# A vision block with routed experts on one core: identity products on TensorE, earlier row numbers, another order of turns

**Profiler page.** One profiled execution on the slowest core, in us unless ns is written; L12 is line 12 of the kernel. 1 busy time (PEld: TensorE's weight loads), 2 busy tenths in 40 slices (PEclk: granted clock), 3 DMA queues, 4 the chain that ended last, 5 costly groups with the idle time before them and its releaser, 6 DMA issues. The chain is left out here.

```text
span 1672.3 us, 24384 instructions
## 1 busy us (share of the span) xinstructions
PE 1485.2 (89%) x8815; PEld 715.1 (43%) x8815; DVE 1186.4 (71%) x1906; ACT 687.6 (41%) x828; POOL 480.5 (29%) x447
## 2 busy tenths in 40 slices
PE   4569999999999999998999999999999996089972
PEld 2234444445444444454444444444444443066651
DVE  4867788886887888768878887777556764057762
ACT  1124444444444444444444444444444443044441
POOL 4712222101023343010244420105200000747776
PEclk9999999999999999999999999999999998599996
DMA  8100000200000002000000000000000000245540
GB/s 312 51 1 1 1 1 1 52 1 1 26 7 10 10 11 68 1 1 26 5 7 7 8 11 1 1 26 19 10 1 1 1 1 26 60 109 143 142 109 1
DMA packets 35122, 53.13 MB, mean 32 GB/s; under 512 B 9391, under 2 KB 28360, under 8 KB 33468
## 3 DMA queue, kind: packets, MB, share of 16 engines
q1 hardware_dynamic: 26128, 42.79, 8.7%
q0 software_dynamic: 8640, 8.77, 1.7%
q10 hardware_dynamic: 236, 0.01, 0.0%
HBM read 27.81 MB, written 28.15 MB: 33 GB/s over the span
## 5 line engine op out<-in xcount | busy, mean ns | idle before, releaser
L1030 ACT ACTIVATE p<-ps_sa 128x1024 f32<-128x1024 f32 x512 | 524.4, 1024 | 662.1 <-PE ps_sa L845 659.6
L1296 DVE TENSOR_REDUCE mx<-ps_sa 128x2 f32<-128x1024 f32 x512 | 621.6, 1222 | 242.5 <-PE ps_sa L655 226.7
L764 PE MATMUL ps_o<-p,xn 128*64 128x512 f32 x2048 | 553.2, 619 | 0.5 <-ACT oT L982 0.3
L837 PE MATMUL ps_sa<-q,xT 64*128 64x512 f32 x1024 | 253.0, 490 | 7.8 <-ACT p L1030 6.6
L528 POOL DMA_INDIRECT slots_x<-xw,put_at x128 | 129.4, 1011 | 429.6 <-DVE put_at L1670 237.5
L655 PE MATMUL ps_sa<-xT,q 64*128 64x512 f32 x1024 | 214.6, 415 | 13.9 <-DVE mx L1296 11.1
L837 PEld LDWEIGHTS ps_sa<-q,xT 64*128 64x128 f32 x1024 | 95.9, 184 | 278.7 <-ACT p L1030 246.3
L845 PE MATMUL ps_sa<-q,xT 64*128 64x512 f32 x1024 | 206.5, 399 | 0.0
L839 PE MATMUL ps_sa<-q,xT 64*128 64x512 f32 x1024 | 203.4, 393 | 0.0
L764 PEld LDWEIGHTS ps_o<-p,xn 128*64 128x64 f32 x2048 | 101.7, 135 | 184.7 <-issue 175.6
L603 POOL DMA_INDIRECT out<-p,add_at x142 | 143.1, 1007 | 62.4 <-issue 39.0
(11 more groups left out here) (229 smaller groups left out, 1288.4 us busy)
## 6 DMA issues: line engine op xcount, KB each, us to landing
slots_x<-h SPq DMA_DIRECT2D x16, 650.0 KB, 8.5
h<-in_experts SPq DMA_DIRECT2D x72, 130.0 KB
xm<-slots_x SPq DMA_DIRECT2D x72, 130.0 KB
xh<-in_x SPq DMA_DIRECT2D x8, 528.0 KB, 6.1
xc<-in_x SPq DMA_DIRECT2D x8, 512.0 KB, 8.1
out<-h SPq DMA_DIRECT2D x4, 1024.0 KB, 3.8
out<-p,add_at POOLq DMA_INDIRECT x142
slots_x<-xw,put_at POOLq DMA_INDIRECT x128, 2.2
```

What stands on the lines that cost most here:

```text
L764: mm = pe.matmul(ps_o[D * i:D * (i + 1), :], xn[:, t // G % 2, 2 * j + i, :], p32[:, j % R32, i * 512:(i + 1) * 512], start=(j == 0), stop ...
L837: pe.matmul(ps_s[:, 2 * (j % SB) + half, :], xT[rows, x, 0, keys], q1[rows, t % 3, :], start=True, stop=False)
L1030: act.activation(p32[:, j % R32, :], ps_s[:, 2 * (j % SB):2 * (j % SB) + 2, :], ACT.Exp, scale=SCALE).then_inc(p_ready, 1)
L1296: dve.tensor_reduce(mx[:, a % QT, 2 * (a // QT):2 * (a // QT) + 2], a_pair(base + p), AX.X, ALU.max).then_inc(a_used, 2)
```

**Starting point.**

- time, median of 3 runs: 1673.57 us (1672.85 to 1674.43)
- the profiled execution: its time, its span: 1674.08 us, 1672.3 us
- TensorE busy over the span: 1485.2 us (89%)
- VectorE, ScalarE, GpSimd busy: 1186.4, 687.6, 480.5 us
- last attention product ends: 1403.9 us
- LayerNorm's wait on TensorE, before line 704: 5.0 us, until 1410.7 us
- last image's puts, first to last issue: 1421.0 to 1460.8 us, 1.28 us apart
- last put landed: 1463.0 us
- TensorE's longest wait, before line 886, for the first rows: 49.0 us, until 1467.0 us
- adds to the output (line 603): 142, from 1481.2 to 1667.3 us

**Computes.**

```python
h = tok(x)                                   # (4, 4096, 64): per-pixel 3x3 filter
h = h + attention(layernorm(h))              # one head, softmax over all tokens of the image
t = layernorm(h).reshape(T, 64)              # T = 16384
probs = softmax(t @ gate_w + gate_b)
idx, prb = argmax(probs), max(probs)         # one expert of 8 for each token
pos = rank of the token within its expert;  kept = pos < C        # C = ceil(1.25 T / 8)
buf[idx, pos] = t                            # dropped where pos >= C
ybuf = relu(buf @ w1 + b1) @ w2 + b2         # 64 -> 256 -> 64
y = nan_to_num(ybuf[idx, pos] * prb * kept)
out = h + y
```

**Patch.** TensorE multiplies the identity by itself in two waits: 16 times while LayerNorm of the last tokens runs, and 38 and 10 times around the landing of the last puts. The sync engine reads the row numbers of the first five chunks before it waits for the puts. In TensorE's and ScalarE's order, `turn_in(k + 1)` and its copy move behind `hidden(k)` and its activation, so that chunk 0's first product no longer follows chunk 1's turn.

```diff
-            def load_rows(k):
-                for i in range(2):
-                    t = 2 * k + i
-                    at = sp.value_load(tile_at[0:1, 0, t:t + 1], min_val=0, max_val=E * CAP)
+            def row_places(k):
+                return [sp.value_load(tile_at[0:1, 0, t:t + 1], min_val=0, max_val=E * CAP) for t in (2 * k, 2 * k + 1)]
+
+            def load_rows(k, places):
+                for i, at in enumerate(places):
                     sp.dma_start(xm[:, k % XR, 2 * i:2 * i + 2, :],
                                  slots_x[bass.ds(at, TILE), :].rearrange("(p a) d -> p a d", p=P)).then_inc(xm_in[k % XR], 16)
...
             for k in range(XR):
                 load_weights(k)
+            ahead = [row_places(k) for k in range(XR)]
             for q in range(KT):
                 sp.wait_ge(put_done[q], 16 * QN * B)
...
-                load_rows(k)
+                load_rows(k, ahead[k] if k < XR else row_places(k))
...
+            def keep_busy(n):
+                for _ in range(n):
+                    pe.matmul(ps_s[:, 0, 0:P], ident[:], ident[:], start=True, stop=True)
...
                 project(B * G - 1)
+                keep_busy(16)
                 pe.wait_ge(h_ready, B * G)
...
+            for q in range(KT - 1):
+                pe.wait_ge(put_done[q], 16 * QN * B)
+            keep_busy(38)
+            pe.wait_ge(put_done[KT - 1], 16 * QN * B)
+            keep_busy(10)
             turn_in(0)
             for k in range(CHUNKS):
-                if k + 1 < CHUNKS:
-                    turn_in(k + 1)
                 hidden(k)
                 if k >= 1:
                     turn_out(k - 1)
+                if k + 1 < CHUNKS:
+                    turn_in(k + 1)
                 result(k)
             turn_out(CHUNKS - 1)
...
             take_xm(0)
             for k in range(CHUNKS):
-                if k + 1 < CHUNKS:
-                    take_xm(k + 1)
                 act.wait_ge(hid_full, 4 * (k + 1))
...
                 ins.then_inc(hid_a, 1)
+                if k + 1 < CHUNKS:
+                    take_xm(k + 1)
                 act.wait_ge(yT_full, k + 1)
```

**Outcome.** The edit hardly moved the run time (-0.3%).

With the change the kernel took 1668.26 us (median of 10 runs, 1666.57 to 1670.23), against 1673.34 us before (10 runs, 1671.82 to 1675.95): ratio 0.997, 95% interval 0.9962 to 0.9978, faster by 5.1 us. The profiled execution took 1668.44 us, its span is 1666.6 us. In the new kernel's lines 761 is the identity product, 894 the turn of the rows, 904 the first product, 923 the turn back, 605 the add.

A forecast was written before the change was run, and what follows sets the result against it. GpSimd's adds, one per 1.28 us from the first add, set the end, so the time moves with that add. 1673.6 - 1.2 (LayerNorm's tail) - 3.0 (start of the experts) = 1669.4 us; range 1666.8 to 1672.5.

The forecast's parts named there:

- LayerNorm's tail: TensorE's wait during the last tokens' LayerNorm: sixteen identity products fit in 5.0 us and keep the clock up, saving 1.2 us.
- the start of the experts: From the puts to GpSimd's first add: earlier rows, warmer clock and new order save 2.6 to 4.4 us, taken as 3.0.
- The identity's price: TensorE's identity products in both waits: about 0.27 us each, taken from a row of four products lasting 1.10 us.
- the 4.4 named for a cheaper identity: Before the experts' first add: 4.4 us saved instead of 2.6 if identity products cost less than assumed.
- the rows' earlier landing: Start of the experts: with row numbers fetched ahead, the first rows land about 1.4 us sooner, near 1465.6 us.
- The adds, taken as unchanged: GpSimd's 142 adds to the kernel's end: one per 1.28 us, so the time moves by what the first add moves.
- The way to slower: Experts' chunks: a late turn holds back the previous result; 5.3 us against 5.13 loses 6 us, net 1675.5; slower 0.07.

**Why the prediction came out as it did.**

Forecast were 1669.4 us and a gain of 4.2; measured were 1668.26 us and a gain of 5.1, inside the range of 1666.8 to 1672.5. The main cause is the one forecast: GpSimd adds rows to the output at a nearly fixed pace from its first add to the end of the kernel, never idle for over 0.32 us between two adds, and the change brings that first add forward. From attention's last copy to the first add the kernel took 77.3 and 77.7 us in two profiles before the change, and 72.2 and 72.5 with it: 5.1 us less on the mean. The adds behind it took 1.3 us longer on the mean, so from attention's last copy to the end the profiles gained 3.9 us. That the medians gained 5.1 says little beside it, as their interval, 3.7 to 6.4 us, holds both numbers. Three steps toward the number missed, and that the forecast gain of 4.2 lies near both is luck, as the misses (0.5 us less in LayerNorm's tail, 1.4 more at the start of the experts, 1.3 given back by the adds) cancel.

- **LayerNorm's tail, forecast at 1.2 us saved.** It gave 0.86 us in one profile and 0.56 in another. The sixteen identity products kept the clock up for the two products right behind them (1.12 to 0.66 us and 1.00 to 0.59), but in the first profile the clock fell again near 1411.4 us, ahead of the count products, which kept their half-clock 0.57 us a line, and in the second it fell during the second product already, which took 0.90 us. The term was mis-sized by taking part of a saving that the clock didn't leave.
- **The identity's price, forecast at 0.27 us from another product's row.** At full clock it is 0.22 us (65 records, two to a product, in 7.26 us), at half clock 0.43 (31 records in 6.63 us), where the forecast took double its 0.27. The 48 products before the experts took 12.65 and 12.94 us in two profiles, and in the first ended 0.36 us before the first rows' turn; the forecast gave them 15.1 us and had them end after the rows, near 1467.8 us, from where it reckoned on as if from 1467.5. The start of the experts gave 4.3 to 4.6 us (first put to first add 60.3 and 60.6, then 56.0 twice), not the 3.0 taken, and near the 4.4 named for a cheaper identity. Of it 1.1 us is the rows' earlier landing (forecast 1.4), the rest the 7.4 us from the rows' turn to VectorE's first operation on them instead of 10.7 (forecast 7.5).
- **The adds, taken as unchanged,** one per 1.28 us. They were longer in both profiles with the change: 187.3 and 185.9 us from first to last against 185.1 and 185.5. All three profiles with the new order lie between 185.9 and 187.3, all four comparable ones with the old order between 185.1 and 185.5. The idle time between the adds is the same in all eight profiles, 42.8 or 42.9 us, so the adds themselves grew: with the new order 35 to 42 of the 142 lasted over 1.02 us, with the old 26 to 32. Every one of these started while VectorE was in one of six operations and ended 0.81 to 0.87 us after it. Most met one of two operations that read two tensors from SBUF: 32 and 22 in the two profiles with the change, 18 and 20 before it. So in these profiles more adds meet VectorE's operations with the new order; by what steps the order does that was not traced. VectorE's three fast operations met only 8 and 7 of the adds with the change. With these three written in a slower form the adds took 183.6 us in the one profile and the kernel 1666.66 us, which is not clear of noise against the change, and still 22 adds lasted over 1.02 us, 12 of them in the rewritten operations.

The way to slower, a chunk of 5.3 us once a late turn holds back a result, didn't come: early chunks follow each other on TensorE in about 4.0 us (the turns of chunks 2 and 3 start at 1469.49 and 1473.47 us), below the 5.1 us of GpSimd's four adds.

Which part pays? The identity products alone took 1670.40 us against 1672.68 (ratio 0.9983, interval 0.9973 to 0.9992), and saved 2.0 to 2.3 us up to the first add. Early row numbers and the new order without them saved 2.3 to 2.6 us up to the first add in the profile, but the times showed no gain clear of noise (1671.19 us, ratio 1.000). Together they saved 5.1 up to the first add, a little more than the sum: a warm TensorE with late rows waits 1.08 us for chunk 1's rows ahead of its first product, and early rows at half clock meet a turn of 1.97 us and a product of 2.08. With the old order put back and the rest kept the kernel took 1670.28 us (ratio 0.9984, interval 0.9974 to 0.9993). From the first put to the first add it took 57.6 us, with the whole change 56.0 in both profiles: about 0.8 us more because the identity products ended later, and 0.9 by the order. What the order is worth in the time stays open.

Of the 5.7 us between the two first profiles' spans, 2.8 were gone before attention ended. That is of the size that chance gives: the kernel before, run again unedited, ended attention 2.4 us sooner than in its own first profile.

**What to carry to other kernels.**

Where one engine works at a fixed pace from its first instruction to the end, what counts is the time of that first instruction and the length of its own instructions, so sum the path up to the first and look at what the others meet. Identity products can keep TensorE's clock up through a wait, but price them from a row of their own form, and let them end before the data come with a margin, as their length moved by over 1 us between runs. Split a profile into stretches and repeat the unedited kernel before giving a difference to the change.

**What the runs showed of the hardware.**

The granted clock rose from its lower level (1.2 GHz) to its upper (2.4 GHz) at different times after the same products began: about 3.1 us in the first profile of the change, 4.2 in the second, 5.6 in two others and 6.1 us with the old order. The 48 products lasted 12.65, 12.94, 13.60, 13.64 and 13.89 us accordingly. The Trainium skill, "TensorE: Matmul & The Clock Gate", Part 1, says that the lower clock is the default and that activity releases it; the trace agrees, as the clock stood at 0.50 while TensorE waited for the puts and at 1.00 once the products had run for a while.

GpSimd's issue of an indirect transfer lasts 0.98 us undisturbed and up to 1.23 us beside VectorE's work. What lengthens it is the VectorE operation that is running when it starts (timeline of the kernel after; line 605 is the add):

```profile
1490.72 0.42 DVE L1725 SCALAR_TENSOR_TENSOR p<-p,att 128x256 f32<-128x256 f32 x1
1490.87 1.12 POOL L605 DMA_INDIRECT out<-p,add_at  x1 [0.31 <-issue]
...
1492.19 0.43 DVE L1730 TENSOR_TENSOR p<-p,xm 128x256 f32<-128x256 f32 x1
...
1492.30 1.17 POOL L605 DMA_INDIRECT out<-p,add_at  x1 [0.30 <-issue]
```

Both adds end 0.85 us after the operation does (1491.14 and 1492.62). Over the eight profiles all 254 adds of over 1.02 us follow this pattern within 0.81 to 0.87 us, while none of the more than 270 adds that started in one of the two operations which read PSUM was long. VectorE's fast operations stretch as well, from 0.29 us to a mean of 0.35 in one line:

```profile
L1724 DVE TENSOR_SCALAR att<-p 128x256 f32<-128x256 f32 x35 | 12.1, 345 | 1.2
L1726 DVE TENSOR_SCALAR att<-p 128x256 f32<-128x256 f32 x35 | 10.9, 311 | 1.2
L1728 DVE TENSOR_SCALAR lg<-p 128x256 int32<-128x256 f32 x35 | 10.2, 292 | 0.0
```

These are groups of the kernel after, from 1474 to 1660 us (busy us, mean ns, idle before). The Trainium skill, "SBUF — State Buffer", section "Who interferes with whom", says that VectorE's two-port modes and GpSimd share a pair of ports which whoever issues first holds for its whole instruction. The trace agrees that the add which starts second is held until the operation's end, but only 8 of the 42 long adds of the first profile with the change met one of the three fast operations, and that these run in such a mode no run here shows. 32 met operations with two tensors from SBUF.
